# A four-part network on eight cores: the first layer's work written out in a new order, its identity made in the main block, its first value shift issued before the last weight loads, and one clearing of semaphores left out

## The edit

The loops over groups and blocks of the first attention are replaced, on all engines, by one list of calls for each engine, in an order of its own. The lists of the second attention and of the FFN are the same calls in another order. The identity is no longer made in a block of its own but by GpSimd at the start of the attention block, and TensorE waits for it there. SyncE issues the value copy of group 0 ahead of the gate loads and the FFN loads. The first run of identity products has 16 instead of 45. The clearing of semaphores between the second attention and the FFN is left out; the barrier stays. The diff, cut to its core:

```diff
-def build_identity(nc, ident):
-    zeroed = nc.alloc_semaphore("ident_zeroed")
-    with nc.Block() as block:
-        @block.gpsimd
-        def _(pool):
...
+def build_identity(nc, pool, ident, zeroed, done):
+    nc.gpsimd.memset(ident[:], 0.0).then_inc(zeroed, 1)
+    pool.wait_ge(zeroed, 1)
+    nc.gpsimd.affine_select(ident[:], ident[:], pattern=[[-1, P]], compare_op=ALU.not_equal,
+                            fill=1.0, base=0, channel_multiplier=1).then_inc(done, 1)
...
-        IDLE = [45, 8, 20, 8]
+        IDLE = [16, 8, 20, 8]
...
                 phases.sync(sp)
+                shift(FIRST)
                 overlay.load_gates(sp)
                 ffn.load(sp)
-                for n in range(GROUPS_ALL - 1):
+                for n in range(1, GROUPS_ALL - 1):
                     shift(At(n))
...
+                build_identity(nc, pool, ident, ident_zeroed, ident_set)
                 nc.gpsimd.memset(mhalf[:], -0.5)
...
-                for n in range(LAST.n):
-                    at = At(n)
-                    for j in range(BLOCKS):
-                        for k in range(2):
-                            turn(at, j, k)
-                        for job in FILL[2 * j]:
-                            fill(at.next(), *job)
-                        scores(*ahead(at, j, 2, False))
-                        if j == 0:
-                            idle(at)
-                        for k in range(2):
-                            mix(at, j, k)
...
+                pe.wait_ge(ident_set, 1)
+                fill(At(0), "x", 0)
...
+                fill(At(0), "v", 3)
+                fill(At(1), "x", 0)
+                scores(At(0), 1)
+                idle(At(0))
+                fill(At(1), "q", 0)
+                fill(At(1), "q", 1)
+                fill(At(1), "q", 2)
+                turn(At(0), 0, 0)
+                scores(At(0), 2)
+                turn(At(0), 0, 1)
+                mix(At(0), 0, 0)
...
-            build_identity(nc, ident)
             with nc.cleanup_on_exit():
                 phase_attention0(nc, ident, X, x, masks, L0_attn_w_qkv, L0_attn_w_out, first, split, constants, phases, ffn)
...
-            with nc.cleanup_on_exit():
-                phase_attention1(nc, ident, X, masks, constants, split, phases, ffn, inputs)
+            phase_attention1(nc, ident, X, masks, constants, split, phases, ffn, inputs)
```

## The computation

```python
x = L0_attn_x                                      # [16, 512, 256] fp32
x = layernorm(x + sliding_window_attention(x))     # 16 heads of 64, window 64, fp32
x = layernorm(x + sqrt((x @ cos(theta + theta_noise))**2 + (x @ sin(phi + phi_noise))**2))
x = layernorm(x + gated(local_window_attention, latent_attention)(x))   # 16 heads of 16, 64 latents
x = layernorm(x + fp4_linear(silu(fp4_linear(x, w_gate)) * fp4_linear(x, w_up), w_down))
# fp4_linear rounds both operands, in blocks of 16 values, to a grid of eight magnitudes
```

## The kernel as it stood

| | before |
|---|---|
| time, median of 3 runs | 397.96 us (396.38 to 439.03) |
| profiled execution, its own time | 398.17 us |
| its span on the slowest core (core 7) | 396.2 us |
| spans of the eight cores | 391.7 to 396.2 us |
| mean granted TensorE clock of the cores | 0.990 to 0.998 |
| TensorE busy | 359.6 us, 91% |
| VectorE busy | 293.1 us, 74% |
| ScalarE busy | 250.6 us, 63% |
| GpSimd busy | 190.5 us, 48% |

### Profiler output for the unedited kernel

One profiled execution on the slowest core, in us unless ns is written; L12 is line 12 of the kernel. 1 busy time (PEld: TensorE's weight loads), 2 busy tenths in 40 slices (PEclk: granted clock), 3 DMA queues, 4 the chain that ended last, 5 costly groups with the idle time before them and its releaser, 6 DMA issues. The chain is left out here.

```text
span 396.2 us, 10851 instructions; the slowest of 8 cores (391.7 to 396.2 us)
## 1 busy us (share of the span) xinstructions
PE 359.6 (91%) x4053; PEld 313.7 (79%) x4053; DVE 293.1 (74%) x1060; ACT 250.6 (63%) x792; POOL 190.5 (48%) x231
## 2 busy tenths in 40 slices
PE   7698999989998999998999999999998879799993
PEld 5686998879887988787888688888786669699872
DVE  1387557867668559578487996979899877979973
ACT  3655365865664666894358899888889843325323
POOL 6003022344222424796562497657784832727633
PEclk9999999999999999999999999999999998899999
DMA  6999000300031044000002010020010000000001
GB/s 142 286 272 246 22 2 2 67 17 2 2 80 30 2 106 109 29 2 2 2 0 55 2 30 15 2 55 5 2 40 4 2 2 1 2 0 13 15 13 67
DMA packets 12627, 17.27 MB, mean 44 GB/s; under 512 B 1568, under 2 KB 9760, under 8 KB 12192
## 3 DMA queue, kind: packets, MB, share of 16 engines
q1 hardware_dynamic: 12576, 16.59, 16.2%
HBM read 10.03 MB, written 1.05 MB: 28 GB/s over the span
## 5 line engine op out<-in xcount | busy, mean ns | idle before, releaser
L405 POOL TENSOR_TENSOR a_probs<-a_probs,a_inv 128x512 f32<-128x512 f32 x32 | 33.4, 1050 | 103.7 <-DVE a_inv L579 103.7
L453 ACT ACTIVATE a_probs<-a_scores,a_negmax 128x128 f32<-128x128 f32 x128 | 49.8, 395 | 6.8 <-DVE a_negmax L208 6.7
L1501 ACT ACTIVATE c_probs<-c_scores,c_negmax 128x128 f32<-128x128 f32 x128 | 49.7, 398 | 0.2
L1377 POOL TENSOR_TENSOR c_probs<-c_probs,c_inv 128x512 f32<-128x512 f32 x32 | 34.2, 1080 | 18.6 <-DVE c_inv L1698 18.5
L208 DVE CUSTOM_DVE_ANT_0 a_scores<-a_score,masks 128x128 f32<-128x128 f32 x128 | 29.0, 283 | 7.1 <-PE a_score L766 6.8
L490 ACT COPY a_probsT<-a_trans 128x512 f32<-128x512 f32 x32 | 17.4, 586 | 22.3 <-PE a_trans L783 22.2
L208 DVE CUSTOM_DVE_ANT_0 c_scores<-c_score,masks 128x128 f32<-128x128 f32 x128 | 29.0, 283 | 3.3 <-PE c_score L2159 2.6
L2779 PE MATMUL d_down<-d_w,d_hT 128*128 128x256 f32 x96 | 24.1, 404 | 2.6 <-ACT d_hT L2820 2.0
L1501 ACT ACTIVATION_READ_ACCUMULATOR c_probs<-c_scores,c_negmax 128x1 f32 x128 | 25.1, 196 | 0.0
L453 ACT ACTIVATION_READ_ACCUMULATOR a_probs<-a_scores,a_negmax 128x1 f32 x128 | 24.6, 193 | 0.0
L2779 PEld LDWEIGHTS d_down<-d_w,d_hT 128*128 128x128 f32 x96 | 18.9, 202 | 6.2 <-ACT d_hT L2820 2.4
(11 more groups left out here) (301 smaller groups left out, 1269.5 us busy)
## 6 DMA issues: line engine op xcount, KB each, us to landing
a_v_shifted<-a_v SPq DMA_DIRECT2D x6, 512.0 KB, 6.3
a_staged<-L_attn_w_qkv SPq DMA_DIRECT2D x5, 512.0 KB, 11.7
c_v_shifted<-c_v SPq DMA_DIRECT2D x12, 128.0 KB, 2.4
x<-L_attn_x SPq DMA_DIRECT2D x4, 256.0 KB, 10.2
a_staged_o<-L_attn_w_out SPq DMA_DIRECT2D x2, 512.0 KB, 13.9
out<-x SPq DMA_DIRECT2D x8, 128.0 KB, 1.7
d_rows<-L_ffn_w_down SPq DMA_DIRECT2D x1, 704.0 KB, 10.4
d_rows<-L_ffn_w_gate SPq DMA_DIRECT2D x1, 640.0 KB, 5.2
```

What stands on the lines that cost most here:

```text
L405: nc.gpsimd.tensor_tensor(e[:], e[:], inv[:, j % 2, k, :].unsqueeze(2).to_broadcast([P, QUAD, 2 * W]), ALU.mult).then_inc(normed, 1)
L453: last = nc.scalar.activation(E[j % 2][k][:, u, :], Sm[k][:, u, :], ACT.Exp, bias=negmax[:, k, u:u + 1], scale=-1.0, accum_out=sums[:, j % ...
L1377: nc.gpsimd.tensor_tensor(e[:], e[:], inv[:, j, k, :].unsqueeze(2).to_broadcast([P, QUAD, 2 * W]), ALU.mult).then_inc(normed, 1)
L1501: last = nc.scalar.activation(E[j][k][:, u, :], Sm[k][:, u, :], ACT.Exp, bias=negmax[:, k, u:u + 1], scale=-1.0, accum_out=sums[:, j, k, u ...
```

## A guess before measuring

TensorE was taken to set the pace from about 40 to 320 us, weight loads the opening, a chain through all engines the FFN. Terms 1.1 + 3.6 + 1.2 + 0.5 = 6.4 us, plus 1 us for order, gave 390.6 us, range 386.5 to 395.5.

## Timing with the edit

The kernel now needs 3.1% less time.

The changed kernel takes 385.28 us (median of 4 runs, 383.12 to 399.15), the kernel before 397.29 us. The ratio is 0.9687, with a 95% interval of 0.9597 to 0.9777. Over such cores the median span is 393.4 us before (393.1 to 393.5 in three series) and 379.6 us after, 13.8 us less.

What follows compares the result with a forecast made beforehand.

Steps and rivals of the forecast that it cites:

- the new order has some 20 us of idle TensorE to draw on outside the opening: Outside the opening, reordered calls would fill some of TensorE's idle time, much of it dependence: given 1 us.
- An earlier start, 1.1 us: At the opening, with the barrier of the identity's block gone, loads and TensorE start about 1.1 us earlier.
- the earlier copy with 29 identity products fewer, 3.6 us: At group 0's value copy, 29 filler products removed are worth 3.3 us, with the wait 3.6 us; copy lands in about 5 us.
- The clearing of semaphores at the FFN's border, 1.2 us: At the FFN's border GpSimd idles 1.47 us against 0.29 us at a plain border; leaving out the clear gains about 1.2 us.
- The clock that fell in the FFN, 0.5 us: Behind the FFN's border the slowest core's granted clock fell to 0.70, on two of eight cores only; counted as 0.5 us.
- The strongest way to the other side, ten holds of 0.8 us by calls placed too early: In engines' strictly ordered lists, calls before their inputs hold all behind; ten 0.8 us holds would undo the gain, ending at 399 us.

Runs made afterwards that it cites:

- the small parts: Kernel before with identity in the attention block, early value copy, 16 identity products and no semaphore clearing, all lists in old order: six executions took 407.3 to 408.2 us.

## Afterwards

### Why the prediction was right and wrong

The direction was right, the size was not: 390.6 us was forecast, with a range that began at 386.5 us, and 385.28 us was measured. **The main cause of the gain is the new order of the first attention, which takes TensorE's waits out of it.** With that order alone put back the spans were 386.8 us instead of 379.6 us on cores at full clock, 7.2 us of 13.8 us, and TensorE's waits in that layer on core 0 were 11.9 us (1.0 us of them for the copy) instead of 3.2 us. The rest is the early start, the early copy with fewer identity products and the clear that is left out, together 5.2 us, and the FFN's new order, 1.3 us.

- **The step that failed: "the new order has some 20 us of idle TensorE to draw on outside the opening, but much of it is dependence; I give it 1 us".** What was priced at 1 us is worth 7.2 us in the first attention (6.4 us of it gained by the second attention's first product) and 1.3 us in the FFN. The row that should have been read is the list of waits: TensorE waited three times 0.83 us ahead of scores, three times up to 1.0 us ahead of products with values, 1.6 us for two norms and 1.0 us for one subtraction. The 0.83 us came back in three groups at the same length, and the new order took all three away, so they belonged to the loop's order and not to the data. 3.2 us are left; whether dependence needs them was not tried.
- **An earlier start, 1.1 us, and the earlier copy with 29 identity products fewer, 3.6 us: right in the sum.** The first load is issued 1.03 us earlier. The sum of 4.7 us is what the first attention's last product with the values moved by when its lists were in the old order, from 182.2 to 177.5 us. The inner split was rougher. In that order TensorE met 1.0 us of waiting for the copy (core 2): the copy is two DMAs, and the second, issued 0.6 us behind the first, took 6.7 us to land there, not 5 us. The 29 products brought 2.4 us there, not 3.3 us.
- **The clearing of semaphores at the FFN's border, 1.2 us: about right.** GpSimd's idle time there fell from 1.47 to 0.43 us, 1.0 us.
- **The clock that fell in the FFN, 0.5 us: right in kind, too small.** The prediction looked at the border only, where two of eight cores lost clock. More cores lost it a little later: four of eight cores ran the first twelve output products in 4.5 us instead of 2.75 us, behind a wait of 1.8 us for the first tile's quantised values. GpSimd and VectorE worked on other tiles before they finished it; the new lists finish it first, so its transposes start 9.7 us after set-up instead of 14.8 us. The slowest core before had both losses: its FFN took 70.8 us, and 65.7 us after. With the FFN's old lists put back the wait returned and the FFN took 67.2 or 69.0 us instead of 65.8 us. Filling the gap of the kernel before with identity products kept the clock up, but moved the kernel by nothing that can be measured (0.9978, 0.9944 to 1.0011).
- **The strongest way to the other side, ten holds of 0.8 us by calls placed too early: did not come.** On core 0 two holds of TensorE over 0.8 us are left in the new first attention behind its start, 1.06 and 1.18 us. But the danger was real in another form: the new place of the zeros on GpSimd holds the FFN's loads until 37.4 us, and had the copy stayed behind those loads, it would have cost 16.7 us (401.96 us).
- **What no term covered: the parts add up only while the clock holds.** At full clock they do, 5.2 + 7.2 + 1.3 = 13.7 us. But everything other than the new orders, put into the kernel before, takes 407.79 us, 10 us more than before, although together it is a gain of 5.2 us at full clock. So a small part's price from its rows is its price only while the clock holds.
- **The new lists of the second attention were not tested alone, and the traces show no gain from them.** From that layer's first product to the FFN's set-up it takes 136.4 to 136.5 us on all cores before, 135.6 and 135.7 us on the two cores at full clock with the old lists and no clearing, and 135.9 to 137.5 us in the changed kernel.

### What to carry to other kernels

Before an order is called bound by dependence, list the waits of the busiest engine and see which return with the same length in each turn of the loop: those are the first candidates for a new order. Their sum is only a rough measure of the gain: here 8.7 us of waits went, 1.0 us of them for a copy, and 5.6 to 7.2 us were gained. When an early step is moved, follow what waits for it on every other engine: here zeros, loads and a copy hung on each other through one queue, and the zeros in their new place would have cost 16.7 us with the copy in its old one. And time a combination, not its parts: with the old lists, taking 29 useless products out brought 2.4 us in the first attention at full clock, but all four executions took 405 to 406 us, with the clock at 0.81 on most cores, where two of four with these products took 392 us.

### What the hardware showed that was not expected

- A third level of TensorE's clock, beside 1.00 and 0.50: a steady 0.81 from about 46 to 207 us, the same in each single microsecond inside it that was looked at. With the old lists and 16 identity products in place of 45, all 14 executions had cores with a mean clock near 0.92, and every such core that was traced had this level; the first attention took 154 us there from its first product with the shifted values to its last product with the values, instead of 139 us. The kernel before had such cores in 4 of 21 executions, the changed kernel in 1 of 4, and with only the FFN's lists put back 4 of 5. TensorE had been busy without a break since 42 us when it began at 46 us, with the last weight loads running. The Trainium skill (TensorE: Matmul & The Clock Gate, section "Seeing it yourself") tells of a peak-current limit that puts a whole die at 13/16 of its clock. The level agrees with the 0.81 here; "the whole die" does not, since in the profiled run of the small parts cores 0 and 1 had it and cores 2 and 3 of the same die ended at 386.5 and 387.9 us at full clock. That current is the reason was not tried.
- Two waits of 1.4 and 0.7 us near each other were followed by the lower of the two usual levels (1.2 of 2.4 GHz, a granted clock of 0.50) on five of eight cores of one execution and not on the others: the same twelve products took 4.53 us on core 2 and 2.86 us on core 3.
- A 1 MB copy inside SBUF, two DMAs of 0.5 MB: the slowest DMA of this tile landed 6.4 to 7.0 us after its issue where the copy went ahead of 2 MB of loads. With the last of the loads issued 2 to 4 us before the copy it was 9.5 to 12.4 us on seven of eight cores, and 12.5 to 13.7 us where they were issued right before it.
